# An expert's ten slot tiles in chunks of 3, 4 and 3 instead of five chunks of 2

## The diff under test

Chunks of 3, 4 and 3 tiles; front products of 384 or 512 columns, each half in a bank of its own (two steps deep); one set of two result banks instead of two sets; a slot ring of ten tiles; slots asked for two chunks ahead (AHEAD) and sums gathered in the chunk's own turn. Slot parts and products lie partly in the buffer of the attention's values, which are therefore loaded and split after the first expert stage.

```diff
-SW = 256
+TILES = (3, 4, 3)
+OFF = (0, 3, 7)
-IN_BUFS = 5
+AHEAD = 2
-CPE = CAP // SW
+CPE = len(TILES)
+SPLIT_STEPS = {2: 0, 4: 1, 6: 2, 8: 3}
...
 # GpSimd, pair(i, last): for q in range(PAIR), b, j = divmod(q, CPE)
-    if not (last and q + 4 >= PAIR):
+    more = not (last and q + AHEAD >= PAIR)
+    ahead = range(TILES[(q + AHEAD) % CPE])
+    if more:
         pool.wait_ge(cur_ready, i * 6 + copies[0])
         pool.sem_inc(pool_step, 1)
-        load_slots(q + 4)
     if j == 0:
+        if more:
+            load_slots(q + AHEAD, ahead[:2])
         all_stored_before(i, q)
         pool.sem_inc(pool_step, 1)
         load_sums(i, q)
-    if j < CPE - 1:
-        if j:
-            rows_free(i, q + 1)
-            pool.sem_inc(pool_step, 1)
-        load_sums(i, q + 1)
+        if more:
+            load_slots(q + AHEAD, ahead[2:])
+    else:
+        rows_free(i, q)
+        pool.sem_inc(pool_step, 1)
+        load_sums(i, q)
+        if more:
+            load_slots(q + AHEAD, ahead)
     pool.wait_ge(result_added, i * PAIR + (layer * LAYER_CHUNKS + q + 3))
     pool.sem_inc(pool_step, 1)
     store_sums(i, q)
...
 # TensorE, front(i, s)
     if ft == 1 and not (last and q + 1 == PAIR):
         slot_transposes(i, q + 1)
...
+    if done >= 2:
+        pe.wait_ge(hid_done, done - 1)
-    for half in range(2):
+    for half, ready in enumerate((first_half, first_done)):
...
-            mm = nc.tensor.matmul(bank[s % 4][:, half * SW:(half + 1) * SW],
-                                  w_in_hl[:, (q // CPE) % 2, a, kt, f0:f0 + P], xT[:, q % 2, c, kt, 0:SW],
+            mm = nc.tensor.matmul(bank[2 * (s % 2) + half][:, 0:width(q)],
+                                  w_in_hl[:, (q // CPE) % 2, a, kt, f0:f0 + P], xT_of(q, c)[:, kt, 0:width(q)],
...
 # TensorE, back(i, s)
-    if ft == 0:
-        pe.wait_ge(result_added, i * PAIR + (layer * LAYER_CHUNKS + q + 1))
-    for sl in range(SL):
+    for sl in range(TILES[q % CPE]):
+        if ft == 0 and sl == 0 and chunk:
+            pe.wait_ge(pair_added, chunk)
+        if ft == 0 and sl == 2 and chunk:
+            pe.wait_ge(result_added, chunk + 2)
...
-            mm = nc.tensor.matmul(bank[4 + q % 2][:, sl * D:(sl + 1) * D],
+            mm = nc.tensor.matmul(bank[4 + sl // 2][:, (sl % 2) * D:(sl % 2 + 1) * D],
...
 # VectorE, back(i, s)
-    for q in range(PAIR):
-        if s == q * FT + (FT + 1 if q % CPE == 0 else FT - 1):
-            add_result(i, q)
+    q, ft = divmod(s, FT)
+    if ft == FT - 1:
+        add_result(i, q)
...
 # the attention's values: raw copy in w_raw, split after the experts
-    act_e.wait_ge(val_loaded, 32)
+    act_e.wait_ge(val_loaded, 16)
+    act_e.wait_ge(second_done, LAYER_CHUNKS)
```

More of the change, by code:

```diff
@@ L25 @@
 CAP = math.ceil(K * TOKENS / E * 1.25)
-SW = 256
-SL = SW // P
+TILES = (3, 4, 3)
+OFF = (0, 3, 7)
+MAX_SL = max(TILES)
 ST_E = CAP // P
@@ L37 @@
 STEPS = PAIR * FT
+SPLIT_STEPS = {2: 0, 4: 1, 6: 2, 8: 3}
+PAIR_SLOTS = 16 * sum(TILES)
 LAYER_STEPS = NPAIR * STEPS
@@ L92, in macaron_kernel @@
         val = sb("val", [P, 2, ST, D], F32R)
-        xT = sb("xT", [P, 2, 2, KT, SW], F32R)
-        m_ring = sb("m_ring", [P, 4, 2, SW], F32R)
+        xT = sb("xT", [P, 2, KT, CW], F32R)
+        m_ring = sb("m_ring", [P, 2, 2, CW], F32R)
         act = sb("act", [P, ACTS, CW])
@@ L97, in macaron_kernel @@
         sqsum = sb("sqsum", [P, 2, CW])
-        slots = sb("slots", [P, IN_BUFS * SL * DR + 2 * SL * D])
+        slots = sb("slots", [P, ST_E * DR + 2 * MAX_SL * D])
         pcol = sb("pcol", [P, 1])
@@ L146, in macaron_kernel @@
         bank = [ctx.enter_context(nc.psum_tensor(f"bank{i}", [P, 512], F32)) for i in range(8)]
-        rows = slots[:, 0:IN_BUFS * SL * DR].rearrange("p (a d) -> p a d", d=DR)
-        io = slots[:, IN_BUFS * SL * DR:].rearrange("p (a d) -> p a d", d=D)
+        rows = slots[:, 0:ST_E * DR].rearrange("p (a d) -> p a d", d=DR)
+        io = slots[:, ST_E * DR:].rearrange("p (a d) -> p a d", d=D)
         marks_b = slots[:].bitcast(BF16)[:, 0:MARKS * MARK_COLS].rearrange("p (m n) -> p m n", m=MARKS)
@@ L164, in macaron_kernel @@
         keep = sq[:, 1, 3 * ST_ALL + 3 * T:3 * ST_ALL + 5 * T].rearrange("p (k t) -> p k t", k=K)
-        slot_in = [rows[:, SL * b:SL * (b + 1), :] for b in range(IN_BUFS)]
-        sum_rows = [io[:, SL * b:SL * (b + 1), :] for b in range(2)]
-        val_raw = (act[:, 2:ACTS, :].rearrange("p a (s d) -> p (a s) d", d=D), sqsum[:].rearrange("p a (s d) -> p (a s) d", d=D))
+        slot_in = [rows[:, OFF[j]:OFF[j] + TILES[j], :] for j in range(CPE)]
+        sum_rows = [io[:, MAX_SL * b:MAX_SL * (b + 1), :] for b in range(2)]
+        val_raw = w_raw[:, 0:ST * D].rearrange("p (s d) -> p s d", s=ST)
         w_flat = w_hl[:].rearrange("p b h n -> p (b h n)")
@@ L175, in macaron_kernel, with xT_of, m_of, width @@
         TP, RT = bank[6], bank[7]
+        val_flat = val[:].rearrange("p h s d -> p (h s d)")
+        def xT_of(q, h):
+            if q % 2 == 0:
+                return xT[:, h, :, :]
+            return val_flat[:, h * KT * CW:(h + 1) * KT * CW].rearrange("p (k n) -> p k n", k=KT)
+        def m_of(s, h):
+            return m_ring[:, s % 3, h, :] if s % 3 < 2 else val_flat[:, (2 * KT + h) * CW:(2 * KT + h + 1) * CW]
+        def width(q):
+            return TILES[q % CPE] * P
+        def rows_before(q):
+            return 16 * sum(TILES[p % CPE] for p in range(q % 2, q, 2))
         x_loaded = [sem(f"x_loaded{c}") for c in range(CH)]
@@ L193, in macaron_kernel @@
         gate_masked, gate_picked = sem("gate_masked"), sem("gate_picked")
-        gate_loaded = [sem(f"gate_loaded{q}") for q in range(4)]
+        gate_loaded = [sem(f"gate_loaded{q}") for q in range(AHEAD)]
         x_back = [sem(f"x_back{c}") for c in range(CH)]
@@ L203, in macaron_kernel @@
         w_hi, w_split = sem("w_hi"), sem("w_split")
-        slot_loaded = [sem(f"slot_loaded{b}") for b in range(IN_BUFS)]
+        slot_loaded = [sem(f"slot_loaded{j}") for j in range(CPE)]
         slot_stored = [sem(f"slot_stored{b}") for b in range(2)]
@@ L291, in add_gates @@
                     sp.wait_ge(xn_stored[b], 16 * (CH // XN + (layer * CH // 2 if b >= 2 else 0)))
-                for q in range(4):
-                    sp.wait_ge(slot_loaded[q], 32 * (layer * 2 * NPAIR + 1))
+                for q in range(AHEAD):
+                    sp.wait_ge(slot_loaded[q], 16 * TILES[q] * (layer * 2 * NPAIR + 1))
                 sp.dma_start(gates_v, half_gate[:]).then_inc(gates_added, 16)
@@ L297, in _ @@
                 store_xn(r)
-                if r == 6:
-                    for h in range(2):
-                        sp.dma_start(val_raw[h], val_v[:, h * (ST // 2):(h + 1) * (ST // 2), :]).then_inc(val_loaded, 16)
                 if r == 3:
@@ L397, in load_first @@
                 def load_first(q):
-                    for s in range(SL):
-                        n = q * SL + s
+                    for s in range(TILES[q]):
+                        n = OFF[q] + s
                         nc.gpsimd.indirect_dma_start(
@@ L403, in load_first, with load_slots @@
                             in_offset=bass.IndirectOffsetOnAxis(ap=rows_in[:, n:n + 1], axis=0)).then_inc(slot_loaded[q], 16)
-                def load_slots(q):
-                    for s in range(SL):
-                        n = q % CPE * SL + s
+                def load_slots(q, tiles):
+                    for s in tiles:
+                        n = OFF[q % CPE] + s
                         nc.gpsimd.indirect_dma_start(
-                            out=slot_in[q % IN_BUFS][:, s, :], out_offset=None, in_=xnorm,
-                            in_offset=bass.IndirectOffsetOnAxis(ap=cur_in[:, q // CPE % 2, n:n + 1], axis=0)).then_inc(slot_loaded[q % IN_BUFS], 16)
+                            out=slot_in[q % CPE][:, s, :], out_offset=None, in_=xnorm,
+                            in_offset=bass.IndirectOffsetOnAxis(ap=cur_in[:, q // CPE % 2, n:n + 1], axis=0)).then_inc(slot_loaded[q % CPE], 16)
                 def load_gates(q):
-                    for s in range(SL):
-                        n = q % CPE * SL + s
+                    for s in range(TILES[q]):
+                        n = OFF[q] + s
                         nc.gpsimd.indirect_dma_start(
@@ L421, in load_sums @@
                 def load_sums(i, q):
-                    for s in range(SL):
-                        n = q % CPE * SL + s
+                    for s in range(TILES[q % CPE]):
+                        n = OFF[q % CPE] + s
                         nc.gpsimd.indirect_dma_start(
@@ L439, in rows_free @@
                 def rows_free(i, q):
-                    pool.wait_ge(slot_stored[q % 2], i * (32 * PAIR // 2) + 32 * (layer * LAYER_CHUNKS // 2 + q // 2 + 1))
+                    pool.wait_ge(slot_stored[q % 2], i * PAIR_SLOTS + (layer * NPAIR * PAIR_SLOTS + 32 + rows_before(q)))
                 def all_stored_before(i, q):
@@ L486, in experts @@
```

(123 more changed lines are left out.)

19 lines of the change are left out of this document (10 added, 9 removed).

## What the kernel has to compute

```python
def moe(xf, Wg, W_in, W_out):            # E = 8 experts, K = 2 choices, F = 512
    probs = softmax(xf @ Wg)
    top_vals, top_idx = top_k(probs, 2)
    # place of each choice in its expert's list; an expert holds C = 1280 slots, later ones are dropped
    keep = loc < C
    gates = top_vals * keep / max(sum(top_vals * keep), 1e-9)
    inp = rows of xf gathered by expert and place          # (E, 1280, 256)
    a, g = split(inp @ W_in, 2)                            # 2 x 512 wide
    out_e = (gelu(a) * g) @ W_out                          # (E, 1280, 256)
    return sum over the two choices of gates * out_e[expert, place]

x = x + 0.5 * moe(layernorm(x), ...)
x = x + attention(layernorm(x), keys, values)   # gelu(scores), rows scaled by their norm, @ values
x = x + 0.5 * moe(layernorm(x), ...)
```

## Where the time went without the edit

| quantity | value |
|---|---|
| median of 3 executions | 1105.9 us (1101.24 to 1108.8) |
| profiled execution, its own time | 1103.28 us |
| span of its profile | 1101.5 us |
| mean granted TensorE clock, share of full | 0.958 |
| PE busy | 1020.6 us (93%), 7922 matmuls |
| PEld busy | 990.6 us (90%) |
| DVE busy | 771.9 us (70%) |
| ACT busy | 413.8 us (38%) |
| POOL busy | 665.8 us (60%) |
| DMA queue of GpSimd | 23680 packets, 56.62 MB, 18.3% of the 16 DMA engines' time |

### Profiler output for the unedited kernel

One profiled execution on the slowest core, in us unless ns is written; L12 is line 12 of the kernel. 1 busy time (PEld: TensorE's weight loads), 2 busy tenths in 40 slices (PEclk: granted clock), 3 DMA queues, 4 the chain that ended last, 5 costly groups with the idle time before them and its releaser, 6 DMA issues. The chain is left out here.

```text
span 1101.5 us, 22318 instructions
## 1 busy us (share of the span) xinstructions
PE 1020.6 (93%) x7922; PEld 990.6 (90%) x7922; DVE 771.9 (70%) x2326; ACT 413.8 (38%) x830; POOL 665.8 (60%) x686
## 2 busy tenths in 40 slices
PE   5859999999999999599999999579999999999996
PEld 4848999999999999588999999479999999999996
DVE  7895877767777687455666655667768787777864
ACT  5623232222322222177777776322222222232221
POOL 5226767777776776444444444177777776777764
PEclk9858999999999999899999999679999999999999
DMA  8645333333333322331100111153343243432220
GB/s 268 203 137 123 115 112 108 114 109 107 107 109 112 97 70 77 125 125 37 41 27 33 40 39 39 58 119 118 116 110 97 90 134 108 118 97 75 59 67 23
DMA packets 73750, 106.42 MB, mean 97 GB/s; under 512 B 21918, under 2 KB 54690, under 8 KB 73584
## 3 DMA queue, kind: packets, MB, share of 16 engines
q0 software_dynamic: 23680, 56.62, 18.3%
q1 hardware_dynamic: 49968, 48.45, 13.9%
HBM read 81.98 MB, written 37.95 MB: 109 GB/s over the span
## 5 line engine op out<-in xcount | busy, mean ns | idle before, releaser
L623 PE MATMUL bank<-xT,w_hl 128*128 128x256 f32 x3840 | 521.2, 286 | 5.0 <-DVE xT L1105 5.0
L623 PEld LDWEIGHTS bank<-xT,w_hl 128*128 128x128 f32 x3840 | 484.9, 193 | 5.8 <-DVE xT L1105 5.8
L855 ACT ACTIVATE act<-bank 128x256 f32<-128x256 f32 x320 | 122.6, 383 | 530.2 <-PE bank L623 530.2
L636 PE MATMUL bank<-w_hl,m_ring 128*128 128x256 f32 x1920 | 283.6, 284 | 4.8 <-DVE m_ring L1138 4.8
L636 PEld LDWEIGHTS bank<-w_hl,m_ring 128*128 128x128 f32 x1920 | 253.0, 192 | 6.7 <-DVE m_ring L1138 6.2
L1134 DVE TENSOR_TENSOR act<-act,bank 128x256 f32<-128x256 f32 x320 | 133.6, 417 | 116.8 <-ACT act L855 110.5
L409 POOL DMA_INDIRECT slots<-normed_tokens,cur_in x144 | 146.7, 1019 | 66.2 <-issue 27.2
L1138 DVE TENSOR_TENSOR m_ring<-act,m_ring 128x256 fp32r<-128x256 f32 x320 | 137.1, 429 | 10.9
L535 POOL TENSOR_TENSOR sqsum<-sqsum,sq 128x512 f32<-128x512 f32 x56 | 74.2, 1325 | 107.7 <-ACT sq L927 107.6
L1136 DVE CAST m_ring<-act 128x256 fp32r<-128x256 f32 x320 | 103.6, 324 | 11.0
L434 POOL DMA_INDIRECT token_sums<-slots,cur_out x80 | 85.4, 1068 | 38.4 <-issue 24.0
(11 more groups left out here) (136 smaller groups left out, 979.2 us busy)
## 6 DMA issues: line engine op xcount, KB each, us to landing
normed_tokens<-xn SPq DMA_DIRECT2D x16, 516.0 KB, 3.6
w_raw<-in_L_ffn_W_in SPq DMA_DIRECT2D x32, 256.0 KB
w_raw<-in_L_ffn_W_in SPq DMA_DIRECT2D x16, 384.0 KB, 3.0
w_raw<-in_L_ffn_W_out SPq DMA_DIRECT2D x16, 384.0 KB
x<-in_L_attn_inputs SPq DMA_DIRECT2D x8, 512.0 KB, 8.5
out_x<-x SPq DMA_DIRECT2D x8, 512.0 KB, 2.9
x<-token_sums SPq DMA_DIRECT2D x7, 512.0 KB, 7.1
slots<-normed_tokens,cur_in POOLq DMA_INDIRECT x144
```

Source lines behind the costliest of these rows:

```text
L623: mm = nc.tensor.matmul(bank[s % 4][:, half * SW:(half + 1) * SW], w_in_hl[:, (q // CPE) % 2, a, kt, f0:f0 + P], xT[:, q % 2, c, kt, 0:SW] ...
L636: mm = nc.tensor.matmul(bank[4 + q % 2][:, sl * D:(sl + 1) * D], m_ring[:, s % 4, a, sl * P:(sl + 1) * P], w_out_hl[:, q // CPE, c, ft, :] ...
L855: nc.scalar.activation(m_act[:, s % 4, :], bank[s % 4][:, 0:SW], ACT.Gelu).then_inc(gelu_done, 1)
```

## A guess before measuring

A ring with GpSimd's work in series was to bound the experts: 73 us each against 45.3, 28 more, 410 us over two layers; values some 5 and clock some 30 added. Forecast 1550 us, range 1440 to 1660.

## Timing with the edit

Change in run time: +45.8%.

| | before | changed |
|---|---|---|
| median | 1104.89 us (1101.24 to 1108.8, 4 executions) | 1611.39 us (1607.94 to 1613.24, 4 executions) |
| ratio | | 1.458, 95% interval 1.453 to 1.463 |
| profiled execution, its span | 1103.28, 1101.5 us | 1612.63, 1610.9 us |
| mean granted TensorE clock | 0.958 | 0.825 |

What follows compares the result with a forecast made beforehand.

Steps and rivals of the forecast that it cites:

- The ring: Expert stages: result q-1, stores, sums, slots, transposes, result q in series, 43 + 30 = 73 us an expert against 45.3.
- the rest: Ring outside GpSimd's work: landing, transposes, front step, VectorE's operations, low slot parts, adds; about 10 us a chunk, 30 an expert.
- The clock term: Whole kernel: a clock that falls when TensorE waits adds some 30 us.
- What wider products can remove: TensorE in the expert stages: 45.3 us down to 40.4, so 4.9 us an expert, 78 us in all.
- The path to the other side: Expert stages: ring's tail hidden behind GpSimd's issues, so GpSimd's 43 us sets an expert; about 1070 us.
- The values split after the experts: Attention's values split after the expert stage instead of inside it: adds some 5 us.

## Review

### Why the prediction was right, and which step missed

The change costs 506 us because GpSimd asks for the slot rows of chunk q+2 only after the result of chunk q-1, its stores and the next sums, while TensorE needs those rows before it can finish chunk q. With the slots alone asked for earlier (three chunks ahead, so before GpSimd waits for the result of chunk q-1) the changed kernel took 1122.9 us instead of 1611.4. With the request order of the change and its distance of two chunks alone put into the kernel before, that kernel took 1761.7 us instead of 1103. That is the main cause, and both runs show it.

Point by point:

- **The ring.** The prediction said that result, stores, sums, slots, transposes and the next result would stand in series, 43 us of GpSimd and 30 us of the rest an expert, 73 us, and about 1550 us in all. In the changed kernel three turns, each from the first store of one chunk's result to that of the next, measure 28.1, 25.1 and 26.2 us, 79.5 in all: GpSimd's work 41.3, the rest 38.2. The mechanism held; the rest was 8 us an expert too short.
- **The clock term, mis-sized.** The prediction took the front step in the ring at full speed, 2.0 to 2.6 us, and set 30 us aside for the clock in the whole kernel, without a row for that figure. Behind an 11.25 us wait TensorE runs 3.7 us at a granted clock of 0.50, and a front step of 384 columns takes 3.95 us there against 2.09 at full speed. The eight transposes ahead of it take 1.63 us against 0.8, where the prediction had 0.4. The Trainium skill, page "TensorE: Matmul & The Clock Gate", section "What's actually happening", says that the default state is throttled and that activity releases it; the trace agrees, with 0.50 in the 3.7 us after the wait and 1.00 in a later stretch of the same turn (333 to 340 us). With TensorE kept busy through the wait by added matmuls an expert takes 72.7 us, 7.0 less, in the first layer and 5.9 less in the second, and the kernel 68 us less even though the added work costs time where there was no wait. Over the 44 chunks of the ring that is an estimated 90 to 100 us of clock and not 30, more than the 61 us by which the forecast was short. The smaller errors nearly cancel, which is luck: GpSimd's work was set 1.7 us an expert too high, the rest at full speed some 1.4 too low (72.7 - 41.3 is 31.4, an estimate, against 30).
- **What wider products can remove: the step that failed.** The prediction priced a column at 0.426 ns from a stretch of the attention, 550 matmuls in 80 us "of mean width 341", and so expected 4.9 us an expert or 78 us in all from 384 and 512 columns. It gave that price to the back products and the transposes too, whose widths the change leaves alone. That stretch is not made of wide products alone. Its groups in the kernel before, 520 to 600 us, TensorE only, by shape (count, busy us, mean ns of one, idle before):

```profile
L729 PE MATMUL bank<-val,w_hl 128*128 128x256 f32 x276 | 36.7, 283 | 0.0
L716 PE MATMUL bank<-w_hl,keyT 128*128 128x512 f32 x132 | 35.2, 401 | 0.0
L568 PE MATMUL bank<-wg,xnT 128*128 128x8 f32 x48 | 5.5, 251 | 0.0
```

Only 408 of the 550 have 256 or 512 columns; 48 have 8. The count by the window hid the mix. Read by start to start on TensorE's timeline the price is another. In the kernel before, a front step of 256 columns; then, in the changed kernel with the slots asked for early, steps of 384 and 512:

```profile
320.47 1.60 PE L623 MATMUL bank<-xT,w_hl 128*128 128x256 f32 x12
321.91 0.88 PE L636 MATMUL bank<-w_hl,m_ring 128*128 128x256 f32 x6
```

```profile
331.45 2.25 PE L649 MATMUL bank<-val,w_hl 128*128 128x384 f32 x12
333.54 1.23 PE L665 MATMUL bank<-w_hl,m_ring 128*128 128x256 f32 x9
334.60 2.91 PE L649 MATMUL bank<-xT,w_hl 128*128 128x512 f32 x12
337.35 1.23 PE L665 MATMUL bank<-w_hl,val 128*128 128x256 f32 x9
```

Twelve matmuls take 1.44, 2.09 and 2.75 us: 120, 174 and 229 ns each, or 0.469, 0.454 and 0.448 ns a column. An expert's fronts fall from 20 x 1.44 = 28.8 to 8 x 2.09 + 4 x 2.75 = 27.7 us, so 1.1 us an expert and 17 us in the kernel, not 78. This step did not enter the forecast sum, in which the ring and not TensorE sets an expert. Even with the ring opened, by asking for the slots early, the change cannot show the gain: an expert takes 46.3 us against 45.7, as TensorE then waits 6.7 us in 240 for the adds, and the kernel stays 1.7% slower than before.

- **The path to the other side.** The prediction gave about 1070 us if the ring's tail were hidden behind GpSimd's issues. With the slots taken out of the ring the wait for them is gone and the time is 1122.9 us: an expert takes 46.3 us and not GpSimd's 43. TensorE alone needs about 44 of them by the price read from start to start: 27.7 for the fronts, 14.1 for the 120 back matmuls (nine take 1.06), some 2 for the transposes.
- **The values split after the experts.** The prediction allowed 5 us. TensorE's wait before the attention's first transposes grew from 12.86 to 19.93 us, 7 us; how much of it is the split and how much the later last stores was not separated.

With the slots asked for early the kernel is still slower than before, by 21.6 us between the two profiled executions (1123.1 against 1101.5). Of these 7.5 are the same wait before the attention (20.34 against 12.86), 9.9 lie in the two expert stages, 0.6 an expert, and 4.2 ahead of the first slot transposes of the two layers. What causes those 4.2 stays open.

### What to carry to other kernels

Before shortening a prefetch distance, follow the request from what releases it to what it feeds: if the consumer stands, in its engine's order, ahead of the event that releases the request, the whole request path joins the period, and every engine can be far from busy. When a request must wait, make it wait for the last reader of its buffer (here the picked gates) rather than for the end of the chunk. Price wider matmuls from start to start of one shape on the timeline, not from a window's instruction count.

### What the runs showed of the hardware

A matmul's cost above its columns hardly depends on width here: 256, 384 and 512 columns took 120, 174 and 229 ns from start to start at a granted clock of 1.00. The 128 columns from 256 to 384 cost 54 ns and those from 384 to 512 cost 55, 0.42 to 0.43 ns a column, which leaves an estimated 11 ns of each matmul that do not grow with its width. The Trainium skill, page "TensorE: Matmul & The Clock Gate", section "Back-to-back issue gap", states about 2.5 ns over the columns for an isolated matmul and says that in a stream of weight loads and matmuls both set the spacing. The rows show the larger spacing in such a stream, where each matmul has weights of its own, up to 512 columns; what of it the weight load makes was not tried.

In the changed kernel TensorE waits 44 times for gathered rows before its transposes, 3.6 to 14.9 us each. Every one of these waits was followed by a slower front step: 3.35 to 4.19 us with 384 columns and 4.07 to 5.23 with 512, against 2.25 and 2.91 for the steps without a wait ahead of them.
